# Unequal key chunks for the row maxima of half of the queries, in a fused attention and expert kernel

**Profile.** How to read it: one execution, slowest core, us unless ns; L and a number is a source line. 1 busy time by engine, 2 the same in 40 slices (tenths; PEclk the granted TensorE clock), 3 DMA queues, 4 the chain that set the end, 5 groups by cost and what they waited for, 6 DMA issues and landing times.

```text
span 425.7 us, 5887 instructions; the slowest of 8 cores (419.6 to 425.7 us)
## 1 busy us (share of the span) xinstructions
PE 387.7 (91%) x2016; PEld 176.3 (41%) x2016; DVE 277.1 (65%) x701; ACT 192.2 (45%) x265; POOL 279.0 (66%) x142
## 2 busy tenths in 40 slices
PE   0755989999999999999999999999999979889997
PEld 0433343332334333443443333223223223479996
DVE  4772969886787868386869686774774807524322
ACT  4324104434724352454326343533644566597541
POOL 8284026988999798849787977997899886120000
PEclk9985559999999999999999999999999969999999
DMA  6899700344400360304003606403201010000000
GB/s 150 236 222 221 222 0 2 73 153 115 149 2 1 78 184 4 77 0 149 0 1 80 186 2 173 148 3 102 95 2 49 0 51 1 1 2 2 14 2 12
DMA packets 13685, 31.50 MB, mean 74 GB/s; under 512 B 2084, under 2 KB 3374, under 8 KB 13656
## 3 DMA queue, kind: packets, MB, share of 16 engines
q1 hardware_dynamic: 13656, 31.14, 26.7%
HBM read 22.72 MB, written 0.33 MB: 54 GB/s over the span
## 4 chain that ended last, share of the span: by engine, by line
PE 73%; DVE 12%; ACT 5%; DMA 4%; issue 3%; SPq 1%; POOL 1%; DVEq 0%; ACTq 0%
PE op L790 20%; PE pa L743 10%; PE st L767 10%; PE st L772 9%; PE pa L880 6%; PE mp L696 3%; DMA ident<-in_ident 2%; DVE st L1074 2%; DMA Q<-arena 2%; PE mp L806 2%; PE mp L697 2%; PE mp L698 2%; ACT E L563 2%; DVE junk L1049 2%; PE st L743 1%
## 5 line engine op out<-in xcount | busy, mean ns | idle before, releaser
L443 POOL TENSOR_TENSOR esum<-esum,E 128x1024 f32<-128x1024 f32 (+1 forms) x83 | 195.3, 2354 | 23.8 <-ACT E L563 16.6
L563 ACT ACTIVATE E<-st 128x1024 f32<-128x1024 f32 (+1 forms) x104 | 106.2, 1022 | 167.1 <-PE st L772 94.3
L790 PE MATMUL op<-E,V 128*64 128x512 f32 (+1 forms) x416 | 111.8, 621 | 0.0
L1052 DVE TENSOR_REDUCE pm<-pa 128x1 f32<-128x481 f32 x112 | 70.3, 652 | 17.8 <-PE pa L743 17.6
L767 PE MATMUL st<-Q,K 66*128 66x512 f16 (+1 forms) x208 | 78.5, 388 | 2.1 <-ACT E L563 2.1
L772 PE MATMUL st<-Q,K 128*128 128x512 f16 (+1 forms) x208 | 79.2, 387 | 0.0
L743 PE MATMUL pa<-K,Q 65*128 65x320 f16 x224 | 75.5, 338 | 0.6 <-issue 0.2
L1049 DVE CUSTOM_DVE_ANT_0 junk<-pa,WB 128x320 f32<-128x320 f32 x112 | 54.2, 489 | 17.6 <-PE pa L743 12.3
L1074 DVE SCALAR_TENSOR_TENSOR st<-WB,anyb,st 128x512 f32<-128x512 f32 (+1 forms) x48 | 48.0, 1016 | 15.2 <-PE st L767 14.3
L743 PEld LDWEIGHTS pa<-K,Q 65*128 65x128 f16 x224 | 21.7, 97 | 67.9 <-DVE pm L1049 37.3
L767 PEld LDWEIGHTS st<-Q,K 66*128 66x128 f16 (+1 forms) x208 | 21.0, 101 | 40.9 <-ACT E L563 24.6
(11 more groups left out here) (156 smaller groups left out, 465.3 us busy)
## 6 DMA issues: line engine op xcount, KB each, us to landing
WB<-bias_rel SPq DMA_DIRECT2D x8, 1536.0 KB, 7.9
K<-arena SPq DMA_DIRECT2D x24, 200.1 KB, 4.6
Q<-arena SPq DMA_DIRECT2D x24, 128.0 KB, 2.4
stage<-in_w SPq DMA_DIRECT2D x4, 512.0 KB, 3.7
arena<-in_w SPq DMA_DIRECT2D x4, 512.0 KB, 6.8
arena<-in_ctxT SPq DMA_DIRECT2D x2, 512.0 KB, 8.8
arena<-in_rope_k SPq DMA_DIRECT2D x2, 512.0 KB, 9.8
stage<-in_wq SPq DMA_DIRECT2D x2, 512.0 KB, 10.3
```

The source lines that it names most:

```text
L443: pool.tensor_tensor(acc[0:r], acc[0:r], E[0:r, n % ERING, :], ALU.add).then_inc(s["sum_up"], 1)
L563: act.activation(E[0:r, n % ERING, :], stp[n % 2][0:r, :], ACT.Exp).then_inc(s["e_up"], 1)
L790: last = pe.matmul(op[hf * D:hf * D + D, :], V[0:r, b, t, g * D:(g + 1) * D], E[0:r, n % ERING, hf * 512:hf * 512 + 512], start=(t == 0), ...
L1052: dve.tensor_reduce(pm[:, hq, c:c + 1], src, AX.X, ALU.max).then_inc(s["pa_max"], 1)
```

**Timings so far.**

- time, median of 3 runs: 424.19 us (422.19 to 473.33)
- the profiled execution's own time: 427.48 us
- its span (slowest core, core 3): 425.7 us
- spans of the 8 cores: 419.6 to 425.7 us
- mean granted TensorE clock, by core: 0.952 to 0.976

**Reference program.**

```python
Q, K = rope(layernorm(x) @ Wq), rope(ctx @ Wk)          # [16, 256, 64], [4, 1601, 64]
scores = Q @ K.T * 64**-0.5                             # each key head serves 4 query heads
scores += rel_pos_bias[:, clip(abs(i - j), 0, 383)]     # constant from a distance of 383 on
attn = softmax(where(mask, scores, -1e9))
x = x + tanh(g_x) * (attn @ (ctx @ Wv)).reshape(256, 1024) @ Wo
p = softmax(layernorm(x) @ gate_w.T)                    # 8 experts, the best 2 weighted
x = x + tanh(g_f) * sum(top2_weight * (gelu(xn @ w1 + b1) @ w2 + b2))
```

**Patch.** The query tiles with q = 0 keep their chunks (320 and 320 keys with bias, 481 and 480 without). Those with q = 1, half of the groups, take 512 with bias and three times 363 without. The scratch tile that the reduction with bias writes grows from 2 x 320 to 2 x 512 columns, and the compiler's scratch for dynamic DMA is set to 8192 instead of its default.

```diff
-CHUNKS = ((0, 320, True), (320, 320, True), (640, 481, False), (1121, 480, False))
-NCH = len(CHUNKS)
+CHUNKS = (((0, 320, True), (320, 320, True), (640, 481, False), (1121, 480, False)),
+          ((0, 512, True), (512, 363, False), (875, 363, False), (1238, 363, False)))
+NCH = len(CHUNKS[0])
@@
-        junk = sb("junk", [128, 2, 320])
+        junk = sb("junk", [128, 2, 512])
@@ TensorE, chunk(v, i)
-                k0, n, _ = CHUNKS[c]
+                k0, n, _ = CHUNKS[hq % QT][c]
@@ VectorE, chunk(v, i)
-                k0, n, with_bias = CHUNKS[c]
+                k0, n, with_bias = CHUNKS[q][c]
@@
-    nc = bacc.Bacc("TRN2", target_bir_lowering=False, num_devices=1)
+    nc = bacc.Bacc("TRN2", target_bir_lowering=False, num_devices=1, dynamic_dma_scratch_size=8192)
```

**Forecast.** TensorE was taken to pace the kernel between first scores and experts. A third of 4.8 us lost at third chunks, 1.6, less 0.3 saved ahead of the loop, gave about +1: 425.2 us, range 421.5 to 429.0.

**Effect.** Change in run time: +0.92%.

| | before | after |
|---|---|---|
| median | 424.4 us (4 runs) | 427.91 us (4 runs, 427.38 to 428.84) |
| ratio | | 1.0092, 95% interval 1.0054 to 1.0131 |
| the profiled execution: own time, span | 427.48, 425.7 us | 427.38, 425.6 us |

The kernel became slower by 0.9%, inside the range of 421.5 to 429.0 and by more than the +1 us that was forecast. (One of the 4 runs before, of 473.33 us, was disturbed and is not in the ratio.)

A forecast was written before the change was run, and what follows sets the result against it.

The forecast's parts named there:

- TensorE keeps its matmuls and VectorE's work hardly moves: Changed groups: TensorE keeps 1601 columns and four matmuls; VectorE stays at 2.28 us, saving one 0.08 us accumulator read, 2.7 us over 32 groups.
- The first unit's chunks, ahead of the loop, save 0.3 us: First unit's four groups, ahead of the loop: the only VectorE saving that can be on the path, 0.3 us of 2.7.
- The third chunk comes 0.28 us later, 0.05 of which its own narrower matmul gives back: Four-chunk steps: third chunk awaits the first's reduction; its matmul ends 0.08 later, the reduction takes 0.20 longer; 0.05 returns.
- The rope round is pushed by about the same and not in addition: Rope round behind the third chunk: already waits 0.29 us for VectorE and is pushed about as much, not on top.
- A third of 21 x 0.23 = 4.8 us is left, net +1: Three steps in each of 7 units: at most 4.8 us, a third left through VectorE's freed time and GpSimd's pacing; 1.6 - 0.3.
- Slower by over 2% if both pushes add up in every step: Third-chunk and rope-round pushes adding in all 21 steps, 21 x (0.23 + 0.28), about 435 us; slower by over 2%: chance 0.06.

**Why the range held and the size did not.**

The change made the kernel 0.9% slower: 427.91 us against 424.4, ratio 1.0092 (1.0054 to 1.0131). The forecast was 425.2 us, between 421.5 and 429.0, on the view that TensorE would wait longer for its third chunk and that two thirds of this would be lost in slack. A step here is one block of 128 keys; those changed are the steps 5, 7 and 9 of each of 7 units, in which four chunks of the q = 1 tiles run, the third ahead of the product with V and the fourth behind it. In many of them a rope round follows: TensorE's projection matmuls for a later unit, whose result VectorE rotates before the next such round can start. The loss is in the loop over the units: the time between its first and last reduction of the maxima grew from 266.4 to 269.5 us.

**Main cause.** Putting a reduction of 512 columns with bias first delays everything that stands behind it in VectorE's queue and that TensorE needs back in the same step. In steps with a rope round that is the rope round: TensorE's matmuls of it start 3.15 us into the step instead of 3.00, right behind VectorE's last operation of the previous round, 0.08 because the first chunk's matmul is wider and 0.07 because the first two reductions take longer. The 0.15 us come back as step time without rest: the step grows from 3.67 to 3.82 us, and the fourth unit of the loop, which has a rope round in each of its three changed steps, grew by 0.44 us. With the three short chunks first and the wide one last, the same instructions put the rope round at 2.89, that unit at 0.32 us less than before the change, and the kernel at 424.06 us (ratio 0.9972, 0.9950 to 0.9994). With the wide chunk second the rope round came at 3.30, the unit took 0.90 us more, and the kernel 427.57 us (ratio 1.0045, 1.0008 to 1.0083).

In steps without a rope round the wait that costs is the third chunk's, whose PSUM bank is freed by the reduction of the first. It starts 0.25 us later there, of which 0.10 come back because the third and the fourth chunk are narrower, and the step grows from 2.86 to 3.01 us. With the third chunk issued behind the product with V the same step took 2.73 us, and the step behind it 3.25 instead of 2.83; with the wide chunk second, which frees that bank early, it took 2.79 and the step behind it 2.83. That both kinds of step lose 0.15 us is a coincidence of two different sums.

Point by point:

- *TensorE keeps its matmuls and VectorE's work hardly moves* (2.7 us less): right, with a smaller size. The new widths took 0.692 and 0.530 us against 0.69 and 0.53 expected; VectorE's busy time fell by 1.4 us in the trace and not by 2.7, and by that measure alone the kernel should have become no slower.
- *The first unit's chunks, ahead of the loop, save 0.3 us*: not seen. That pass of VectorE took 15.7 to 16.7 us on the 8 cores before, 16.2 in the mean, and 15.7 to 16.3 after, 16.0 in the mean; cores of one run differ by more than what was sought.
- *The third chunk comes 0.28 us later, 0.05 of which its own narrower matmul gives back*: right in size (the product with V starts 0.23 later in a step with a rope round, 0.20 in one without), wrong as the thing that costs where a rope round follows. With the third chunk issued behind the product with V, the fourth unit took 43.42 us, with it ahead 43.41; on the kernel before, the same move left it at 42.97.
- *The rope round is pushed by about the same and not in addition*: it is pushed by 0.15, about two thirds of the size given, and this push is the cost there, where the sum had counted the other wait. That the two do not add up was right.
- *A third of 21 x 0.23 = 4.8 us is left, net +1*: this step failed. About two thirds are left. The 21 changed steps grew by 0.146 to 0.182 us each, 3.3 us in all. In a step with a rope round the 0.23 us at the product with V are not what sets its length: with that product moved 0.5 us earlier, by issuing the third chunk behind it, the step still took 3.82 us. The forecast counted on slack (VectorE's freed time, GpSimd's pace) that these steps do not have; with a rope round a step's period is a ring of VectorE (two reductions, then the rope arithmetic) and TensorE (rope matmuls, then the first score and chunk matmul), and GpSimd stands outside it. In a step without one, the two narrower chunks did give back 0.10 of 0.25, and no more. The range held because 0.15 us, 21 times, is still below 1% of the time.
- *Slower by over 2% if both pushes add up in every step*: did not happen, since they run in parallel. With the wide chunk second the third chunk no longer waited, and the rope round came later still.

The Trainium skill, "Trainium Architecture — The Big Picture", section "Inside one NeuronCore", says that the engines run their own instruction streams in parallel and meet only at semaphores. The runs fit that: with equal instructions on each engine, the order of four chunks alone moved the time between the first and the last reduction of the maxima from 266.0 to 269.5 us.

The two side edits, a larger scratch tile and a smaller scratch for dynamic DMA, cost nothing: alone they gave 425.16 against 425.18 us (ratio 0.9997, 0.9974 to 1.0019).

The 3.1 us in the loop are the net of the 3.3 us in the changed steps and some smaller terms. VectorE makes a few pauses of some 0.35 us of step time (last section); the change adds one in the fifth unit and removes one each in the second and the sixth. That is why the second unit grew by 0.10 and not by 0.45 us, and the fifth by 0.80: without the pauses the loss would be 0.3 us larger. Of the growth of 0.63 us in the first unit 0.51 are its three changed steps; the rest is the net of its early steps, of which one took 1.6 us longer on one or two cores in four of the seven kernels, old chunks or new. What stays open is the cause of the pauses, and what lengthens that early step. The measured 3.5 to 3.9 us of total time and the 3.1 of the loop agree within the interval of the ratio.

**What to carry to other kernels.**

When two engines hand small buffers back and forth in program order, find in a step which return ends last, and time a change by how far it moves that return; the sum of an engine's work, and a stall that stands ahead of another wait, say little. Ahead of something that the other engine waits for, put the short pieces first and the long one last, and look what then follows the long one: where no rope round stood between, the step behind grew by 0.23 us. Before removing a wait, look what stands behind it in the same queue: the third chunk's stall was removed here by moving the chunk and by putting the wide one second, and in the steps with a rope round neither gained anything.

**What the runs showed of the hardware that was not expected.**

VectorE paused for 0.43 us ahead of one reduction, with nothing that the profile shows it waiting for. On the slowest core of the kernel after, in step 8 of the fifth unit:

```profile
248.96 0.49 DVE L1050 CUSTOM_DVE_ANT_0 junk<-pa,WB 128x320 f32<-128x320 f32 x1 [0.43 <-issue]
```

The pause stood at the same instruction on each of the 8 cores (0.43 or 0.44 us), in all four kernels with the new chunks whatever their order. TensorE then stood idle for 0.36 us ahead of the rope round, and the step took 4.02 us instead of 3.67. The three kernels with the old chunks lack it there and have one of the same length elsewhere, in step 8 of the second unit (4.03 us instead of 3.67); on the slowest core of the kernel before:

```profile
127.85 0.49 DVE L1049 CUSTOM_DVE_ANT_0 junk<-pa,WB 128x320 f32<-128x320 f32 x1 [0.44 <-issue]
```

They have another in step 8 of the sixth unit (3.18 us instead of 2.86 in the kernel before). Counted through VectorE's recorded instructions, with those that only wait or signal, the pauses stand at numbers 316 and 700 of the old program and 572 of the new, which are 256 and 128 apart. That points to the place in VectorE's program and not to the work done there; the 32 instructions fewer of the new program then let the same place fall on another step. It is inferred from three places; no run moved a pause on purpose, and what happens there stays open.

A reduction with bias also starts later behind its matmul than a plain one: 0.52 us from the start of a matmul of 320 columns and 0.60 of one of 512, against 0.36 of one of 363 without bias. The code raises one more semaphore between the wait and that reduction; whether this is what takes the time was not tried either, but it is part of why three plain chunks in front did better than the kernel before.
